# Ranking steps paired inside a product tile, and the edge list built beside the products

### What does this kernel compute?

```python
def _L0_gnn_ref(x, edge_index, edge_attr, W1, b1, W2, b2, W3, b3, W4, b4, gamma, beta):
    def mish(x):
        return x * jnp.tanh(jax.nn.softplus(x))
    src, dst = (edge_index[0], edge_index[1])
    edge_feat = jnp.concatenate([x[src], x[dst], edge_attr], axis=-1)
    h = mish(edge_feat @ W1 + b1)
    messages = mish(h @ W2 + b2)
    agg = jax.ops.segment_sum(messages, dst, num_segments=x.shape[0])
    u = mish(jnp.concatenate([x, agg], axis=-1) @ W3 + b3)
    out = u @ W4 + b4
    y = x + out
    mu = jnp.mean(y, axis=-1, keepdims=True)
    var = jnp.mean(jnp.square(y - mu), axis=-1, keepdims=True)
    return (y - mu) * jax.lax.rsqrt(var + LN_EPS) * gamma + beta
...
x = _layernorm(x + _L0_gnn_ref(...), axis=-1)
x = _layernorm(x + _L1_gnn_ref(...), axis=-1)   # convolution and linear attention
x = _layernorm(x + _L2_gnn_ref(...), axis=-1)   # eight attention heads over edges
x = _layernorm(x + _L3_gnn_ref(...), axis=-1)   # mean of neighbours
```

### What does the change do?

Four things are done. (1) The ranking of edges starts at round 11 of the product loop, and each round from there on does two ranking steps, so 80 steps take 40 rounds; the one-hot matrices, the count of edges and its prefix sums are made in pieces during rounds 2 to 10, and the weights are loaded and split block by block, the first product's ahead of the others. The loop body for each engine is written in `one_round`, with rounds 24 to 47 in a hardware loop. (2) The stage `list_edges` is gone: its work is a generator whose pieces run on SyncE, VectorE and TensorE from round 53 on, with the keys spread and compared ten tiles at a time. (3) The edge attributes are loaded in eight pieces, in rounds 2 to 9. (4) The weights W2, W3 and W4 are loaded inside `edge_messages`; VectorE splits W2 ahead of its first tile, and GpSimd splits the two others between its gathers. Smaller moves, not shown: two memsets of a later stage go from GpSimd to VectorE, and three waits are placed later.

```diff
+def in_rounds(eng, rounds, loop, unroll, one_round):
+
+
+    first, last = loop
+    assert first % unroll == 0 and (last - first) % unroll == 0
+    for i in range(first):
+        one_round(i, i % unroll)
+    with eng.Fori(0, (last - first) // unroll, 1) as turn:
+        step = turn * unroll + first
+        for u in range(unroll):
+            one_round(step + u, u)
+    for i in range(last, rounds):
+        one_round(i, i % unroll)
...
-                load_weights(sp, weights, [(w[:, 0:2 * KC, :], W1[0:2 * D, :]), (w[:, 2 * KC:, :], W3[0:D, :])])
-                sp.dma_start(bias[0][:, :], row_of_all(b1)).then_inc(weights, 16)
-                sp.dma_start(bias[2][:, :], row_of_all(b3)).then_inc(weights, 16)
-                sp.dma_start(rec[:, :, 2:], attr.rearrange("(p t) d -> p t d", t=SC)).then_inc(attr_in, 16)
-                sp.wait_ge(packed, 2)
-                sp.dma_start(sorted_edges[E:NSORT, :], padding[:, :]).then_inc(padded, 16)
+                load_weights(sp, weights[0], [(w[:, 0:KC, :], W1[0:D, :])])
                 sp.wait_ge(zeroed, 2)
+                sp.dma_start(xt[0][:, :], rows(x, 0)).then_inc(x_in[0], 16)
+                load_weights(sp, weights[1], [(w[:, KC:2 * KC, :], W1[D:2 * D, :])])
+                sp.dma_start(xt[1][:, :], rows(x, 1)).then_inc(x_in[1], 16)
+                load_weights(sp, weights[2], [(w[:, 2 * KC:, :], W3[0:D, :])])
+                sp.dma_start(bias[0][:, :], row_of_all(b1)).then_inc(bias_in, 16)
+                sp.dma_start(bias[2][:, :], row_of_all(b3)).then_inc(bias_in, 16)
+
+                def load_attr(part):
+                    t = part * (SC // 8)
+                    sp.dma_start(rec[:, t:t + SC // 8, 2:],
+                                 attr.rearrange("(p t) d -> p t d", t=SC)[:, t:t + SC // 8, :]).then_inc(attr_in, 16)
...
-                over_tiles(sp, NT, 4, (0, load), (2, store))
+                def list_on_sync():
+
+                    sp.wait_ge(padded, 16)
+                    for s in range(4):
+                        sp.wait_ge(scattered[s], 16 * SC // 4)
+                    sp.dma_start(lst[:, :, :], sorted_edges[:, 0:2].rearrange("(t p) c -> p t c", p=P),
+                                 allow_slow_non_contiguous=True).then_inc(read, 16)
+                    yield from pause(3)
+                    sp.wait_ge(key_rows_made, 1)
+                    sp.dma_start(edge_keys, key_rows[:, :]).then_inc(keys_stored, 16)
+                    yield
+                    sp.wait_ge(keys_stored, 16)
+                    for n, t in enumerate(range(0, NET, CHUNK)):
+                        size = min(CHUNK, NET - t)
+                        wait(sp, same_made, n - 1)
+                        sp.dma_start(key_part[n % 2][:, 0:size, :],
+                                     bass.AP(tensor=edge_keys.tensor, offset=edge_keys.offset + t * P,
+                                             ap=[[0, P], [P, size], [1, P]])).then_inc(spread[n % 2], 16)
+                        if n > 0:
+                            yield from pause(2)
+
+                listing = list_on_sync()
+
+                def one_round(i, s):
+                    if not isinstance(i, int) or 2 <= i < NT:
+                        load(i, s)
+                    if not isinstance(i, int) or 2 <= i < NT + 2:
+                        store(i - 2, (s - 2) % 4)
+                    if isinstance(i, int) and 2 <= i < 10:
+                        load_attr(i - 2)
+                    if isinstance(i, int) and i == 10:
+                        sp.wait_ge(packed, 2)
+                        sp.dma_start(sorted_edges[E:NSORT, :], padding[:, :]).then_inc(padded, 16)
+                    if isinstance(i, int) and i >= LIST:
+                        next(listing, None)
+
+                in_rounds(sp, NT + 2, LOOP, 4, one_round)
+                for _ in listing:
+                    pass
+                for s in range(2):
+                    sp.wait_ge(spread[s], 16 * len(range(s, -(-NET // CHUNK), 2)))
                 for s in range(2):
                     for n in range(NPROD):
                         sp.wait_ge(stored[n][s], 16 * len(range(s, NT, 2)))
-                sp.wait_ge(padded, 16)
 
             @block.vector
             def _(dve):
...
+                def prepare():
+
+                    nc.vector.tensor_tensor(hi_all[:, :, :], hi_f[:, :].unsqueeze(2).to_broadcast([SR, SC, NT]),
+                                            c["count"][0:SR, 0:NT].unsqueeze(1).to_broadcast([SR, SC, NT]),
+                                            ALU.is_equal).then_inc(hot, 1)
+                    yield
+                    for t in range(0, SC, SC // 2):
+                        nc.vector.tensor_tensor(lo_all[:, t:t + SC // 2, :],
+                                                lo_f[:, t:t + SC // 2].unsqueeze(2).to_broadcast([SR, SC // 2, P]),
+                                                c["count"][0:SR, :].unsqueeze(1).to_broadcast([SR, SC // 2, P]),
+                                                ALU.is_equal).then_inc(hot, 1)
+                        yield
+
+                    yield
+                    dve.wait_ge(hist, 1)
+                    nc.vector.tensor_copy(deg[:, :], p_tile[:, 0:NT]).then_inc(prefix, 1)
...
+                    yield from pause(2)
+                    dve.wait_ge(end_sum, 1)
...
+                    nc.vector.tensor_copy(count[0][:, :], p_tile[0:NT, P:2 * P]).then_inc(counted, 1)
 
...
+                def list_on_dve():
+
+                    nc.vector.memset(c["join"][:, :], 0.0).then_inc(blank, 1)
+                    nc.vector.memset(c["join_row"][:, :], float(ZROW)).then_inc(blank, 1)
+                    nc.vector.memset(c["keys"][:, NET:], float(NOKEY))
+                    nc.vector.tensor_tensor(earlier[:, :], c["upto"][0:NET, 0:NET], c["ident"][0:NET, 0:NET],
+                                            ALU.subtract).then_inc(join, 1)
+                    dve.wait_ge(tile_based, 1)
+                    nc.vector.tensor_copy(base_f[:, :], tile_base[:, :]).then_inc(join, 1)
+                    yield from pause(2)
+                    dve.wait_ge(read, 16)
+                    nc.vector.tensor_copy(c["keys"][:, 0:NET], lst[:, :, 1]).then_inc(keyed, 1)
+                    for n, name in enumerate(("src_list", "dst_list")):
+                        nc.vector.tensor_copy(c[name][:, :], lst[:, :, n])
+                    yield
+                    dve.wait_ge(turned_keys, 1)
+                    nc.vector.tensor_copy(key_rows[:, :], p_look[0:NET, 0:P]).then_inc(key_rows_made, 1)
+                    dve.wait_ge(key_rows_made, 1)
+                    nc.vector.tensor_scalar(first_key[:, :], key_rows[:, :], key_rows[:, 0:1], None, ALU.is_equal)\
+                        .then_inc(join, 1)
+                    dve.wait_ge(join, 3)
+                    nc.vector.tensor_reduce(in_first[:, :], first_key[:, :], mybir.AxisListType.X, ALU.add)\
+                        .then_inc(join, 1)
+                    dve.wait_ge(join, 4)
+                    dve.wait_ge(blank, 2)
+                    nc.vector.tensor_tensor(c["join_row"][0:NET, :], in_first[:, :], base_f[:, :], ALU.add)\
+                        .then_inc(join, 1)
+                    yield from pause(3)
+                    for n, t in enumerate(range(0, NET, CHUNK)):
+                        size = min(CHUNK, NET - t)
+                        dve.wait_ge(spread[n % 2], 16 * (n // 2 + 1))
+                        nc.vector.tensor_copy(firsts[:, t:t + size], key_part[n % 2][:, 0:size, 0]).then_inc(join, 1)
+                        nc.vector.tensor_tensor(c["same"][:, t:t + size, :], key_part[n % 2][:, 0:size, :],
+                                                c["keys"][:, t:t + size].unsqueeze(2).to_broadcast([P, size, P]),
+                                                ALU.is_equal).then_inc(same_made, 1)
+                        yield from pause(2)
+                    dve.wait_ge(join, 5 + -(-NET // CHUNK))
+                    nc.vector.scalar_tensor_tensor(c["join"][0:NET, 0:NET], firsts[0:NET, :], key_rows[:, P - 1:P],
+                                                   earlier[:, :], ALU.is_equal, ALU.mult)
+
+                preparing, listing = prepare(), list_on_dve()
+                dve.wait_ge(weights[0], 16)
+                fill_w(dve, range(0, KC))
+
+                def one_round(i, s):
+                    some = not isinstance(i, int)
+                    if some or 1 <= i <= NT:
+                        rest(i - 1, (s - 1) % 4)
+                    if not some and i == 1:
+                        for n in range(1, NPROD):
+                            dve.wait_ge(weights[n], 16)
+                            fill_w(dve, range(n * KC, (n + 1) * KC))
+                        dve.wait_ge(bias_in, 32)
+                    if some or 2 <= i <= NT + 1:
+                        evacuate(0, i - 2, (s - 2) % 4)
+                    for u in range(2):
```

(178 more changed lines are left out.)

128 lines of the change are left out of this document (34 added, 94 removed).

### Where does the old version spend its time?

The page is one execution under the profiler, slowest core; times in us unless marked ns, Lnnn a source line. Parts: engine busy times, 40 slices in busy tenths (PEclk is TensorE's granted clock), DMA queues, the critical chain, the costliest instruction groups (busy, mean ns, idle before and its releaser), DMA issues. The chain is left out here.

```text
span 3830.5 us, 61755 instructions
## 1 busy us (share of the span) xinstructions
PE 3324.5 (87%) x15228; PEld 2487.9 (65%) x15228; DVE 2630.1 (69%) x5868; ACT 1406.4 (37%) x3144; POOL 2002.1 (52%) x2301
## 2 busy tenths in 40 slices
PE   6999999939999799999777999588796669975999
PEld 4888888826666577777523887577684137741777
DVE  5333333339999599999823998799343768853899
ACT  0111111108999566666533111355212112221222
POOL 1111111156666399999754776334574657754332
PEclk9999999969999899999888999677798989998999
DMA  3333333355555344444297666577452979978898
GB/s 115 119 116 116 116 116 116 116 159 151 162 161 163 119 139 144 143 142 142 90 286 255 210 217 195 188 256 251 124 169 82 315 268 305 309 278 308 273 295 266
DMA packets 400003, 717.77 MB, mean 187 GB/s; under 512 B 101226, under 2 KB 103833, under 8 KB 399770
## 3 DMA queue, kind: packets, MB, share of 16 engines
q1 hardware_dynamic: 333610, 524.76, 41.4%
q0 software_dynamic: 66288, 191.78, 16.5%
HBM read 421.49 MB, written 294.76 MB: 187 GB/s over the span
## 5 line engine op out<-in xcount | busy, mean ns | idle before, releaser
L445 DVE TENSOR_TENSOR sort_res<-sort_p_out,sort_bias 128x512 f32<-128x512 f32 x158 | 109.3, 692 | 390.2 <-PE sort_p_out L242 390.2
L242 PE MATMUL sort_p_out<-sort_w_lo,sort_xT_hi 128*128 128x512 f32 x948 | 371.1, 391 | 0.0
L242 PE MATMUL sort_p_out<-sort_w_hi,sort_xT_hi 128*128 128x512 f32 x948 | 370.6, 391 | 0.0
L548 POOL CAST sort_pos_i<-sort_rank 125x1 int32 (+1 forms) x80 | 17.0, 212 | 570.4 <-DVE sort_rank L434 513.6
L242 PE MATMUL sort_p_out<-sort_w_hi,sort_xT_lo 128*128 128x512 f32 x948 | 271.7, 408 | 0.0
L242 PEld LDWEIGHTS sort_p_out<-sort_w_lo,sort_xT_hi 128*128 128x128 f32 x948 | 178.2, 188 | 40.3
L242 PEld LDWEIGHTS sort_p_out<-sort_w_hi,sort_xT_hi 128*128 128x128 f32 x948 | 178.1, 188 | 39.8
L1903 POOL TENSOR_TENSOR heads_xt<-heads_xt,heads_shift_row 128x512 f32<-128x512 f32 x79 | 106.3, 1348 | 185.8 <-DMA heads_xt<-x 158.4
L520 ACT COPY sort_res<-sort_p_out 128x512 f32<-128x512 f32 x79 | 46.4, 587 | 415.1 <-PE sort_p_out L242 415.1
L242 PEld LDWEIGHTS sort_p_out<-sort_w_hi,sort_xT_lo 128*128 128x128 f32 x948 | 166.6, 189 | 26.4
L927 DVE COPY sums_res<-sums_p_sum 128x512 f32<-128x512 f32 x158 | 107.7, 690 | 90.4 <-DMA sums<-sums_res 61.7
(11 more groups left out here) (469 smaller groups left out, 10672.9 us busy)
## 6 DMA issues: line engine op xcount, KB each, us to landing
sums<-sums_res SPq DMA_DIRECT2D x237, 256.0 KB, 4.4
from_src<-sort_res SPq DMA_DIRECT2D x79, 256.0 KB, 2.0
from_dst<-sort_res SPq DMA_DIRECT2D x79, 256.0 KB, 2.6
from_x<-sort_res SPq DMA_DIRECT2D x79, 256.0 KB, 2.0
sums<-messages_res SPq DMA_DIRECT2D x79, 256.0 KB, 2.0
update_fx<-from_x SPq DMA_DIRECT2D x79, 256.0 KB, 2.6
x<-update_res SPq DMA_DIRECT2D x79, 256.0 KB, 3.8
conv_xt<-x SPq DMA_DIRECT2D x79, 256.0 KB, 3.0
```

What stands on the lines that cost most here:

```text
L242: ins = nc.tensor.matmul(out, x_half[:, i, :], w_half[:, j, :], start=n == 0, stop=n == len(products) - 1)
L445: nc.vector.tensor_tensor(res[n][s % 2][:, :], p_out[n][:, :], bias[n][:, :], ALU.add)\
```

### What were the times without the change?

| what | value |
|---|---|
| time, median of 3 runs (range) | 3837.05 us (3835.3 to 3838.2) |
| the profiled execution: its time, its span | 3832.15 us, 3830.5 us |
| TensorE busy | 3324.5 us (87%) |
| VectorE busy | 2630.1 us (69%) |
| GpSimd busy | 2002.1 us (52%) |
| mean granted TensorE clock | 0.934 |

### Did it help?

Faster: a run takes 1.4% less time than it did.

The changed kernel takes 3783.3 us (median of 4 runs, 3779.76 to 3785.07) against 3836.18 us before in the same comparison (4 runs): the ratio is 0.9863, with a 95% interval of 0.9851 to 0.9875, or 52.9 us less.

A forecast was written before the change was run, and what follows sets the result against it. TensorE was taken to set the time in the products, 9.32 us per tile, so gains come from its waits. Start 18 + list 44 - messages 10 + later stages 2 = 54 us, to 3783 us; range 3762 to 3804 us.

The forecast's parts named there:

- The list stage counted as hidden: Between last product and messages: the whole stage with its barrier hidden beside rounds 53 to 80, saving 44 us.
- The start: Ahead of and in the first product rounds: 34 us saved less the time returned, 18 us net.
- the gross part: Start of the kernel: first product near 18 us, first tile ending near 32 us instead of 66 us, saving 34 us.
- the rate at which the weights were expected to arrive: Start of the kernel: 1 MB of weights at 142 GB/s takes about 7 us after its issue.
- The part given back: First rounds: 80 counting matmuls about 8 us, wait for the last one-hot half about 6 us, ragged rounds 2 us.
- Two ranking steps per round cost what they did: Product loop: pairing only moves work, so 79 product tiles and 80 steps cost TensorE about the same as before.
- The forecast's way to a slower kernel: Product loop: 40 paired rounds each wait 2 us, messages start 15 us back, about 3870 us; chance of slower 0.03.
- Later start of the messages: Message stage: W2 and W3, 2 MB, queue ahead of the first attribute rows and VectorE splits W2 first, costing 8 us.
- GpSimd's halves in the message stage: Message stage: GpSimd's making of weight halves there was put at a cost of 2 us.
- Later stages: Stages behind the messages: a gain of about 2 us.

### Why the time came as predicted, and which terms missed

The main cause of the 52.9 us is that two stretches in which TensorE stood still were filled with products, and not that work was saved: TensorE ran 15228 matmul instructions in both kernels and was busy for 3321 us after 3325 us. Listing the sorted edges had stood between the last product and the messages; with the list alone put back behind the last product the kernel took 3817.85 us, 34.5 us more. With the preparation alone put back ahead of the first product, it took 3796.71 us, 13.4 us more. A smaller part is no overlap: with the preparation ahead of the products and its 80 counting matmuls back in their hardware loop as well, it took 3801.87 us, and the messages began another 8.8 us later.

- **The list stage counted as hidden, 44 us.** Measured: the lead grows by 43.3 us between the last product's end and the first load of the messages, from 27.0 to 70.3 us. Of these, 34.5 us are the hidden chain of transfers; 8.8 us went with the stage itself: 2.7 us of them lay between the last store of the products and the read of the list, and 5.3 us between storing the key rows and spreading them. The forecast put the list's work beside the products at no cost; with the list behind the products, these ended 1.8 us earlier.
- **The start, 18 us net.** This term was mis-sized: the first stage ends 27.0 us earlier. Most of the miss, 6.4 us, lies in the gross part, which was put at 34 us, with the first product near 18 us and the first tile's end near 32 us; the first product came at 15.43 us, the tile ended at 26.5 us and leads by 40.4 us. The step that failed there is the rate at which the weights were expected to arrive. It was an average, 142 GB/s from 10 to 40 us of the kernel before, over a stretch in which the queue was busy for a part only: 355 GB/s were moved there from 12 to 16 us, 90 GB/s from 16 to 20 us. In the changed kernel it was 368 GB/s from 10 to 16 us, and VectorE could begin to split the first block 5.8 us after its load was issued (9.99 less 4.21). Its splitting ran until 23.44 us and was the last thing that the first tile's products waited for:

```profile
9.99 0.43 DVE L251 CAST sort_w_hi<-sort_w 128x512 fp32r<-128x512 f32 x1 [3.38 <-DMA sort_w<-in_L_gnn_W_dram]
...
23.50 1.19 PE L279 MATMUL sort_p_out<-sort_w_hi,sort_xT_lo 128*128 128x512 f32 x4 [0.15 <-DVE sort_w_lo L253]
```

The part given back was put at 16 us and came to 13.4 us: the wait for the last one-hot half was 6.19 us as foreseen (6 us), but the 80 counting matmuls took 4.6 us and not 8 us, a figure for which the forecast showed no row. In the hardware loop of the kernel before they took 22 us; written out and in a row, 4.78 us.
- **Two ranking steps per round cost what they did.** This held: 9.91 us with two and 8.63 us without, against 9.32 us with one in each round. The forecast's way to a slower kernel, 2 us of waiting in each paired round, did not occur.
- **Later start of the messages, 8 us given back.** Measured 9.0 us. With W3's load alone put behind the first attribute rows, TensorE started 3.6 us earlier after the stage's first load, so for these 3.6 us the loads in front of the rows are shown to be the mechanism. That W2's load, as large as W3's, makes up the rest is not shown.
- **GpSimd's halves in the message stage, 2 us.** This term was mis-sized too: another 8.9 us are lost between the first TensorE instruction and the end of the stage. GpSimd had idle time for this work, and the price fell on VectorE, which is busy for 306 of 310 us in the middle of that stage: a VectorE instruction with two operands in SBUF took 0.68 us alone, and 1.21 to 1.78 us where it began during a GpSimd subtraction. One of W3's subtractions and the VectorE instruction beside it:

```profile
822.19 1.30 POOL L240 TENSOR_TENSOR w_lo<-messages_w_in,w_hi 128x512 fp32r<-128x512 f32 x1
822.85 1.21 DVE L983 TENSOR_TENSOR messages_first_z<-messages_first_z,messages_part 128x512 f32<-128x512 f32 x1
```

From tile to tile the stage takes 5.25 us in both kernels, except where GpSimd splits. Taken tile by tile, 1.0 us of the loss lies ahead of VectorE's first `messages_second_z`, where GpSimd's first casts fall, 2.7 us in the tiles with W3's splitting (four of them take 5.86 to 5.88 us) and 5.0 us in the last tiles, with W4's; the 62 tiles between differ by 0.1 us in all. VectorE's five instructions of that kind, in 79 tiles each, were busy for 278.0 us after 271.4 us, so the stretching is 6.6 us of the 8.9 us; the rest is not explained. With the subtractions of W4 computed twice, five VectorE instructions of about 1.75 us stood at the end of the stage where three were, and the stretch from the first of these subtractions to the end of the stage grew by 2.8 us.
- **Later stages, 2 us gained.** Not measurable: the stages behind the messages took from 2545.8 to 2552.5 us in the traces of the changed kernel and the variants of it that were run.

So the sum came out at 3783 us partly by luck: an understated start (9 us) and an understated loss in the messages (8 us) cancelled.

The Trainium skill, page "SBUF — State Buffer", section "Who interferes with whom", says that a VectorE instruction with two SBUF inputs contends with a GpSimd instruction that reads SBUF. The trace agrees: the VectorE instruction that began at 1195.58 us, in the middle of a GpSimd subtraction, ended at 1197.36 us, 0.55 us after that subtraction.

### What carries over to other kernels?

Look for stretches in which the limiting engine stands still between stages, and ask whether the chain of small transfers in them can run in the slack of a stage ahead: here a chain of 34.5 us cost the products 1.8 us once it ran beside them. Price a load by a stretch in which its queue is busy, and not by an average over one in which it also rests: the forecast took 142 GB/s from such an average, and 368 GB/s were moved while the weights came. Work that moves with it isn't free because its engine is idle; ask which busy engine it meets, as GpSimd's splitting met VectorE. When a forecast's total is met, check its terms one by one, as two errors, of 8 and 9 us, cancelled here.

### What did the runs show of the hardware that was not expected?

- 80 small matmuls (125x79, bf16) took 4.78 us written out and 22 us in a hardware loop of 13 a turn that addresses its operands by the loop's register: 3.26 us for 13, with 0.43 us idle between turns.
- GpSimd's subtraction is stretched as well, from some 1.29 us to 1.71 to 1.75 us, where a VectorE instruction with both operands in SBUF is under way when it begins. Beside VectorE instructions with one operand in PSUM it began at 822.19 us and took 1.30 us.
- A GpSimd cast stretches VectorE too: beside one of 1.07 us that began at 1189.91 us, the VectorE instruction of 1190.42 us took 1.09 us instead of 0.68 us.
